# Gated cross-attention and feed-forward on one core: K and V of two heads projected together, a pipeline four units deep, and shared stage boundaries

## What was changed

K and V of both K/V heads of an iteration are projected in one pass over 512 weight columns, into two banks, in the first four of the eight steps (now called units), and kept; the last four units project q alone. The pipeline has four units from the projection of q to the output projection, and it no longer runs through empty units at the start. The first cell of rows is loaded, normalised and transposed alone, and the other three inside the first units. In the last quarter the iterations normalise, transpose and dot with the router's weights the rows of the feed-forward's first group, and the last iteration brings the first expert's weights and part of the second's instead of attention weights of a next one. The first group's first products stand between the last products of the attention. The feed-forward's loop is unrolled, and no group is prepared after the last.

```diff
-STEPS = 2 * CELLS
-NCELL = NIT * STEPS
+UNITS = 2 * CELLS
+NUNIT = NIT * UNITS
 PIECE = 512
-PIECES = 10
-RING = 5
-WCOLS = PIECES * PIECE
-
-SPLITS = [(0, 1, 2), (3, 4, 5), (6, 7), (8, 9)]
+RING = 4
+Q0, Q1, KV, O0, O1, SLOTS = 0, 4, 8, 12, 16, 20
+FIRST = 8
+TURNS = 20
+LATE = 12
 TILE = CH * NB * 2 * S
 VIS = int(S * 0.3)
 LN_EPS, RMS_EPS = 1e-5, 1e-6
...
+        ps_q, ps_kv, ps_tq, ps_s, ps_tp, ps_o, ps_y = (bank(n, 2 if n == "kv" else 1) for n in ("q", "kv", "tq", "s", "tp", "o", "y"))
+        ps_kv0, ps_kv1 = ps_kv[:, 0:512], ps_kv[:, 512:1024]
+        banks = [ps_q[:, :], ps_kv0, ps_kv1, ps_tq[:, :], ps_s[:, :], ps_tp[:, :], ps_o[:, :], ps_y[:, :]]
+        q_bank = [ps_kv1 if s in (5, 7) else ps_q[:, :] for s in range(UNITS)]
+        kv_all = ps_kv[:, :].rearrange("p (b k h d) -> p k b h d", b=NB, k=2, h=2)
...
+        def iterations(eng, body):
+            body(0, 0)
+            with eng.Fori(1, ITS) as it:
+                body(it, 0)
+            for q in range(1, QUARTERS - 1):
+                with eng.Fori(q * ITS, (q + 1) * ITS) as it:
+                    body(it, q)
+            with eng.Fori((QUARTERS - 1) * ITS, NIT - 1) as it:
+                body(it, QUARTERS - 1)
...
+            def load_piece(it, j):
+                n = FIRST + it * TURNS + j
...
+                elif last and j < 12:
+                    src = w1_v[:, j - 8, :]
+                elif last and j < 20:
+                    src = w2_v[:, j - 12 if j < 16 else 8 + j - 16, :]
+                elif last:
+                    src = out_rows(gp * (2 * GRP) + GRP + j - 20)
...
+            sp.dma_start(y[:, 0, :], x_rows[:, 0, :]).then_inc(x_in[0], 16)
+            sp.dma_start(ident, consts[:, 0:P]).then_inc(s_cst, 16)
+            for c in range(CH):
+                sp.dma_start(raw[:, c, :], wq_v[:, c, 0:PIECE]).then_inc(ld[c], 16)
...
+            for j in range(CH):
+                sp.dma_start(first_raw(4 + j), kv_src(j, 0)).then_inc(kv_in[j], 16)
+            sp.dma_start(y[:, CELLS + 1, :], c_rows[:, 1, :]).then_inc(c_in[1], 16)
+            for c in range(2, CELLS):
+                sp.dma_start(y[:, c, :], x_rows[:, c, :]).then_inc(x_in[c], 16)
+                sp.dma_start(y[:, CELLS + c, :], c_rows[:, c, :]).then_inc(c_in[c], 16)
...
+            for k in range(LATE):
...
+            ln_power(0)
+            for n in range(4):
+                first_low(n)
+            ln_power(1)
+            for n in range(4, FIRST):
+                first_low(n)
...
+                    for j in pieces_of(it, s):
+                        low_piece(it, j)
+                    if s == prep_stage(it, q):
+                        ln_power(it + CELLS)
+                    if s < CELLS:
+                        pool.wait_ge(k_eps, it * CELLS + s + 1)
+                        pow_(ssk[:, 2, :], ssk[:, 1, :], 2 * NB).then_inc(k_pow, 1)
...
-            def turn(it, src):
-                if src == 1:
-                    pe.wait_ge(xn_set, it + CELLS + 1)
-                    turn_into(ps_tq, xn, lat_t)
-                else:
-                    pe.wait_ge(crow_in, it * 16 + 16)
-                    turn_into(ps_tq, crow, ctx_t)
...
+            def turn_k(it, c):
+                pe.wait_ge(vlo_set, it * CELLS + c + 1)
+                pe.wait_ge(k_set, it * CELLS + c + 1)
+                for k in range(2 * NB):
+                    last = nc.tensor.transpose(ps_kv0[:, k * P:(k + 1) * P], khat[:, k // 2, k % 2, :], ident)
+                last.then_inc(tk_done, 1)
+
+            def project_kv(b, par, c_):
+                hi, lo = kvt_cell(kvt_hi, par, c_), kvt_cell(kvt_lo, par, c_)
                 rows = lambda t, c: t[:, c, b * 2 * S:(b + 1) * 2 * S]
-                return split_product(ps_kv[:, b * 2 * HD:(b + 1) * 2 * HD], [
-                    (rows(hi, c), rows(lo, c), wkv_at(w_hi, wpar, c), wkv_at(w_lo, wpar, c)) for c in range(CH)])
+                return split_product(ps_kv1 if b else ps_kv0, [
+                    (rows(hi, c), rows(lo, c), w_slot(w_hi, KV + c), w_slot(w_lo, KV + c)) for c in range(CH)])
...
+            def iteration(it, q):
+                start = isinstance(it, int) and it == 0
+                par, prep, p = q % 2, prep_stage(it, q), it + CELLS
+                for s in range(UNITS):
+                    i = it * UNITS + s
+                    if s == 0:
+                        if not start:
+                            pe.wait_ge(w_lo_set, it * TURNS)
+                            pe.wait_ge(lat_lo, (q + 1) * CELLS)
+                            pe.wait_ge(ctx_lo, p if q < QUARTERS - 1 else NIT)
+                    if s == CELLS:
+                        pe.wait_ge(w_lo_set, it * TURNS + 12)
+                    if start and s < CELLS:
+                        pe.wait_ge(lat_lo, s + 1)
+
+                    def turned_before():
+                        if s - 1 == prep + 2:
+                            pe.wait_ge(lat_lo, p + 1)
+                        if s - 1 == prep + 3 and q < QUARTERS - 1:
+                            pe.wait_ge(ctx_lo, p + 1)
+                        if since(it, s, 1):
+                            turn_q(i - 1)
+
+                    if 1 <= s <= CELLS:
+                        turned_before()
+                        project_q(i, s, par)
+                    else:
+                        if s == 5:
+                            pe.wait_ge(vlo_set, it * CELLS + CELLS)
+                            pe.wait_ge(k_set, it * CELLS + CELLS)
+                        elif since(it, s, 2):
+                            pe.wait_ge(q_set, i - 1)
+                        project_q(i, s, par, (lambda c: pe.wait_ge(w_lo_set, c + 1)) if start and s == 0 else None)
+                        turned_before()
+                    if start and s == 0:
+                        pe.wait_ge(xn_set, 2)
+                        turn_into(first_bank[1][1], first_xn[1], lat_t)
+                    if start and s in (1, 2):
+                        pe.wait_ge(c_in[s + 1], 16)
+                        wait(pe, ctx_lo, s if s == 2 else 1)
+                        turn_into(first_bank[0][s + 1], y[:, CELLS + s + 1, :], ctx_t)
+                    if 1 <= s <= CELLS:
+                        turn_k(it, s - 1)
+                    if s < CELLS:
+                        if s == 0:
+                            pe.wait_ge(w_lo_set, FIRST if start else it * TURNS + 4)
+                        if start:
+                            pe.wait_ge(ctx_lo, s + 1)
+                        project_kv(1, par, s)
+                        wait(pe, kT_set, it * CELLS + s)
+                        project_kv(0, par, s).then_inc(kv_done, 1)
+                    if start and s == 0:
+                        pe.wait_ge(c_in[1], 16)
+                        turn_into(first_bank[0][1], y[:, CELLS + 1, :], ctx_t)
+                        pe.wait_ge(xn_set, 3)
+                        turn_into(first_bank[1][2], first_xn[2], lat_t)
+                    if start and s == 1:
+                        pe.wait_ge(xn_set, 4)
+                        pe.wait_ge(lat_lo, 3)
+                        turn_into(first_bank[1][3], first_xn[3], lat_t)
+                    if s == prep + 2:
+                        pe.wait_ge(xn_set, p + 1)
+                        pe.wait_ge(qT_set, i)
+                        turn_into(ps_tq, xn, lat_t)
+                    if s == prep + 3 and q < QUARTERS - 1:
+                        pe.wait_ge(crow_in, it * 16 + 16)
+                        pe.wait_ge(qT_set, i)
+                        turn_into(ps_tq, crow, ctx_t)
+                    if since(it, s, 4):
+                        if s == 0:
+                            pe.wait_ge(w_lo_set, it * TURNS + 8)
+                        if s == CELLS:
+                            pe.wait_ge(w_lo_set, it * TURNS + 16)
+                        project_o(i - 4, (s - 4) % UNITS)
+                    if since(it, s, 3):
+                        weigh_v(i - 3, (s - 3) % UNITS)
+                    if since(it, s, 2):
+                        turn_p(i - 2)
+                    if since(it, s, 1):
+                        if 1 <= s <= CELLS:
+                            pe.wait_ge(kT_set, it * CELLS + s)
+                        scores(i - 1, (s - 1) % UNITS)
 
...
-            turn_h(0)
...
+            N = NUNIT
+            turn_q(N - 1)
+            pe.wait_ge(w_lo_set, FIRST + NIT * TURNS + 4)
+            project_o(N - 4, 4)
+            weigh_v(N - 3, 5)
+            turn_p(N - 2)
+            scores(N - 1, 7)
+            project_o(N - 3, 5)
+            weigh_v(N - 2, 6)
+            pe.wait_ge(lat_lo, NIT + CELLS)
+            up(0, 0, 0)
+            turn_p(N - 1)
+            project_o(N - 2, 6)
+            weigh_v(N - 1, 7)
+            up(0, 0, 1)
+            project_o(N - 1, 7)
+            up(0, 0, 2)
+            pe.wait_ge(exp_set, N)
+            pe.wait_ge(s_masks, 16)
+            strength_sums(0)
+            pe.wait_ge(qT_set, N)
+            up(0, 0, 3)
```

(207 more changed lines are left out.)

918 lines of the change are left out of this document (456 added, 462 removed).

## The program it belongs to

```python
# attention: 32 query heads, 8 K/V heads of 128 numbers, four query heads per K/V head
lat = layernorm(x);  kv = concat([ctx, lat], axis=1)          # (32, 128, 512)
q = rms_norm(heads(lat @ Wq), q_norm_w)
k = rms_norm(heads(kv @ Wk), k_norm_w);  v = heads(kv @ Wv)
p = softmax(q @ k.T / sqrt(128))
x = x + tanh(g_xattn) * (concat_heads(p @ v) @ Wo)
# feed-forward: tanh, gelu and silu experts of 512 x 512, two of the three picked for each batch
h = layernorm(x)
ratio = mean|h[:, 19:]| / (mean|h[:, :19]| + 1e-8)            # one number per batch
score = softmax(concat([h, ratio]) @ gate_w + gate_b)         # per row
out_e = act_e(h @ w1[e] + b1[e]) @ w2[e] + b2[e]
moe = sum of the two experts picked by the first row of a batch, weighted by each row's two top scores
x = x + tanh(g_ffn) * moe
```

## Where the time went without the edit

| what | value |
|---|---|
| time, median of 3 runs | 1768.19 us (1767.62 to 1769.85) |
| span of the profiled execution | 1768.1 us |
| TensorE products (PE) | 1732.8 us, 98% of the span |
| TensorE weight loads (PEld) | 1545.3 us, 87% |
| VectorE (DVE) | 1144.4 us, 65% |
| ScalarE (ACT) | 889.0 us, 50% |
| GpSimd (POOL) | 657.1 us, 37% |
| DMA | 114.61 MB, mean 65 GB/s |
| chain that ended last | PE 96%, DVE 3%, DMA 1% |

### One profiled run, no edit

One profiled execution on the slowest core, in us unless ns is written; L12 is line 12 of the kernel. 1 busy time (PEld: TensorE's weight loads), 2 busy tenths in 40 slices (PEclk: granted clock), 3 DMA queues, 4 the chain that ended last, 5 costly groups with the idle time before them and its releaser, 6 DMA issues.

```text
span 1768.1 us, 30942 instructions
## 1 busy us (share of the span) xinstructions
PE 1732.8 (98%) x10690; PEld 1545.3 (87%) x10690; DVE 1144.4 (65%) x2460; ACT 889.0 (50%) x2667; POOL 657.1 (37%) x621
## 2 busy tenths in 40 slices
PE   6999999999999999999999999999999997999998
PEld 5999999999999999899999999999999995888886
DVE  6666666666666666666666666666656568787786
ACT  5555555555555555555555555555555554222231
POOL 6444444444444444444444444444444442000000
PEclk9999999999999999999999999999999998999999
DMA  5222222222132222121322222222121222011000
GB/s 178 82 56 71 59 71 59 71 60 72 60 119 59 71 59 72 46 71 57 119 60 71 59 71 59 72 60 71 60 71 59 71 66 84 1 48 34 14 24 24
DMA packets 88569, 114.61 MB, mean 65 GB/s; under 512 B 8528, under 2 KB 41808, under 8 KB 88528
## 3 DMA queue, kind: packets, MB, share of 16 engines
q1 hardware_dynamic: 88528, 114.07, 21.2%
HBM read 107.75 MB, written 6.29 MB: 65 GB/s over the span
## 4 chain that ended last, share of the span: by engine, by line
PE 96%; DVE 3%; DMA 1%; issue 0%; ACT 0%; POOL 0%; DVEq 0%; SPq 0%; ACTq 0%; POOLq 0%
PE bank L846 27%; PE bank L844 27%; PE bank L845 27%; PE bank L900 6%; PE bank L877 3%; PE bank L890 3%; PE bank L892 2%; PE bank L851 1%; DVE work L684 1%; PE bank L975 0%; DMA y<-in_x 0%; DVE rows L629 0%; DMA raw<-in_L_ffn_w 0%; DVE kvt_lo L691 0%; DVE kvt_lo L543 0%
## 5 line engine op out<-in xcount | busy, mean ns | idle before, releaser
L844 PE MATMUL bank<-w_hi,kvt_hi 128*128 128x256 f32 (+1 forms) x1536 | 510.4, 332 | 3.6 <-DVE kvt_lo L543 1.9
L846 PE MATMUL bank<-w_hi,kvt_lo 128*128 128x256 f32 (+1 forms) x1536 | 491.0, 320 | 0.0
L845 PE MATMUL bank<-w_lo,kvt_hi 128*128 128x256 f32 (+1 forms) x1536 | 489.4, 319 | 0.0
L344 POOL TENSOR_TENSOR w_lo<-raw,w_hi 128x512 fp32r<-128x512 f32 x330 | 416.9, 1291 | 5.3 <-ACT w_hi L388 5.3
L339 POOL TENSOR_TENSOR ssq<-ssq,half 128x4 f32<-128x4 f32 x128 | 129.3, 1010 | 715.9 <-DVE ssq L564 715.8
L844 PEld LDWEIGHTS bank<-w_hi,kvt_hi 128*128 128x128 f32 x1536 | 291.4, 190 | 25.3 <-issue 4.3
L845 PEld LDWEIGHTS bank<-w_lo,kvt_hi 128*128 128x128 f32 x1536 | 291.4, 190 | 21.0
L846 PEld LDWEIGHTS bank<-w_hi,kvt_lo 128*128 128x128 f32 x1536 | 290.6, 189 | 20.4
L419 ACT ACTIVATE work<-bank,nmax 128x128 f32<-128x128 f32 x516 | 183.2, 366 | 147.4 <-DVE nmax L590 147.4
L396 ACT ACTIVATE parts<-bank 128x512 fp32r<-128x512 f32 x130 | 78.0, 600 | 333.7 <-PE bank L877 333.7
L844 PE MATMUL bank<-w_hi,parts 128*128 128x512 f32 x520 | 217.5, 418 | 5.7 <-DVE parts L573 5.7
(11 more groups left out here) (145 smaller groups left out, 3285.7 us busy)
## 6 DMA issues: line engine op xcount, KB each, us to landing
raw<-in_L_xattn_Wq SPq DMA_DIRECT2D x128, 256.0 KB, 2.9
raw<-in_L_xattn_Wo SPq DMA_DIRECT2D x128, 256.0 KB, 2.7
raw<-in_L_xattn_Wk SPq DMA_DIRECT2D x64, 128.0 KB, 2.3
raw<-in_L_xattn_Wv SPq DMA_DIRECT2D x64, 128.0 KB, 2.4
raw<-in_L_ffn_w SPq DMA_DIRECT2D x22, 256.0 KB, 2.8
y<-in_x SPq DMA_DIRECT2D x4, 1024.0 KB, 5.1
rows<-in_x SPq DMA_DIRECT2D x16, 256.0 KB, 3.1
rows<-in_ctx SPq DMA_DIRECT2D x16, 256.0 KB, 3.5
```

Of the source, the lines that this page charges most:

```text
L344: nc.gpsimd.tensor_tensor(w_piece(w_lo, par, j), raw[:, j % RING, :], as_fp32(w_piece(w_hi, par, j)), ALU.subtract).then_inc(w_lo_set, 1)
L844: mm(out, a_hi_, b_hi_, start=k == 0, stop=False)
L845: mm(out, a_hi_, b_lo_, start=False, stop=False)
L846: last = mm(out, a_lo_, b_hi_, start=False, stop=k == n - 1)
```

## Forecast, written ahead of the run

TensorE, back to back in the attention, was taken to bound the kernel. Savings of 28 + 9 + 6 + 11 + 3 + 2 = 59 us gave 1709 us; 3 us added for waits made 1712 us, range 1698 to 1732.

## Measured

Run time went down by 2.9%.

The changed kernel takes 1717.46 us (median of 4 runs, 1716.97 to 1720.35); the old one took 1769.02 us beside it. The ratio is 0.9707, 95% interval 0.9694 to 0.9721: 51.6 us less by the medians. The span of the profiled execution is 1716.0 us (1768.1 before). TensorE's busy time fell by 1732.8 - 1696.1 = 36.7 us and its idle time by 35.3 - 19.9 = 15.4 us.

The account below looks back on a forecast made before the run.

Parts of the forecast that it names:

- shorter stream of products: Attention, 128 units: wide K, V products and fewer switches save 0.26 us a unit, 33 us or nearer 28.
- two empty units: Attention: the two empty units that fill the old pipeline go, about 9 us less.
- rows of the last quarter: Idle last-quarter row preparation, the first group's turns and a group prepared after the last: about 6 us less.
- idle time at the hand-over: Between attention and feed-forward: the first feed-forward products can fill the drain, about 11 us less.
- end: Kernel's tail: the unused router dots leave it, about 3 us less.
- start, with the waits of its first units: Start: 2 to 3 us net gain; 3 us added for waits in the first units and at the hand-over.
- one switch less: Each attention unit: three switches from a transpose or score to a product become two, 0.08 us less.
- the 33 us: Attention: 0.26 us for each of 128 units, taken as nearer 28 because the second K, V half follows no switch.
- The counter-forecast: 64 units without K, V: softmax chains hold each up 1.1 us, 11 us lost, 1779 us; slower had chance 0.06.

## Afterwards

### Why the prediction was right

Forecast were 1712 us and 56 us less; measured were 1717.5 and 51.6. As forecast, the gain comes from a shorter stream of products on a TensorE that is never idle in the attention, and from closed holes at the borders of the stages; no single part makes it. The largest is the width of the K, V products: with each wide product made as two narrow ones again, and nothing else changed, an iteration took 89.60 us, the old kernel's 89.55, in place of 88.59, and the kernel 1734.8 us, 15 to 17 more (by the ratios to the old kernel beside each, and by the profiled spans).

| part | forecast, us less | found, us less | from |
|---|---|---|---|
| shorter stream of products, 16 iterations | 28 | 15.4 | 16 x (89.55 - 88.59), traces; run with narrow products |
| two empty units | 9 | about 9 | rows of the old trace, not tried alone |
| rows of the last quarter, transposes of the feed-forward's first group and of an unused fifth one | 6 | 6.6 | 4 x 0.49, 2.9 and 1.75, traces |
| idle time at the hand-over | 11 | 9.3 | 10.4 + 1.4 before, 2.5 after, traces |
| end | 3 | 3.3 | 6.6 - 3.3, traces |
| start, with the waits of its first units | 2, less 3 | 1.0 | 15.2 - 11.4 - 2.8, traces |
| a wait of 1.7 us at the old loop's turn | none | 1.7 | waits of the old trace |
| granted clock | none | about 5 | stretches at 0.50 in both traces |

These make about 51 of the 52.1 us between the two profiled spans. The clock was 0.79 over the old hand-over and 1.00 over the new: of the 6.8 us that the old one lost at 0.50, 1.1 are in the first group's transposes already (2.88 us for 16 transposes, 1.75 at full clock), and at the start the new kernel lost 0.6 us more than the old. This part isn't safe: in two runs that left the order of the new hand-over as it was (narrow products; transposes of the probabilities moved in every unit) the clock fell to 0.50 there for 3.4 and 6.8 us.

That the total came so near is in part luck. The stream was put 12.6 us too high, and the clock and the wait at the loop's turn, for which the forecast had no term, made up for about 7 of them.

**The stream was mis-sized.** The forecast had two terms for a unit: 0.18 us for 12 wide products in place of 24 narrow, and 0.08 us for one switch less (a product behind a transpose or a score). Measured are 0.96 / 8 = 0.12 us in all.

- The cost of a switch does not show. With the transposes of the probabilities moved so that every unit had one switch more, an iteration took 88.54 us and not 88.59 + 0.64. I had read the distance of two starts, 0.31 us behind transposes against 0.23 us, as a cost; but the first of the two products starts that much early by the trace: 0.35 us behind the start of four transposes that take 0.44 us ahead of a score.
- The narrow products were overpriced by the same misreading: of the 1.51 us of half a projection, 0.08 belonged to the transposes ahead, and it was counted for both halves before the 33 us were cut to 28. Inside a run, narrow products start 0.119 to 0.120 us apart and wide ones 0.228, so two narrow cost about 0.011 us more than a wide one; 96 such pairs in an iteration are 1.0 us, and the measured iteration says 0.96.

The Trainium skill (TensorE: Matmul & The Clock Gate, section Back-to-back issue gap) gives the distance of isolated products at full clock as columns / 2.4 ns + 2.5 ns, which would make a product that is split in two 2.5 ns dearer; in this stream it is 10.5 ns (1.01 us / 96), four times that, and the measurement decides.

**The hand-over was sized about right for a partly wrong reason.** The forecast was 11 us, because the feed-forward's first products fill the holes of the drain (the attention's last units, with no new one behind them); this step failed. With these products put behind the drain the kernel took 1719.9 us, 2 to 3 us more at most, and only 2.2 us of holes opened. In the old trace the drain had 6.8 us of holes, each ahead of a product or transpose that waited for the last units' softmax and splits; then came 3.5 us of idle time for the first group's rows (normalise, transpose, split) and 1.4 us for the router. So filling closed 2.2 us, the rest of the change closed 4.6 us in the drain and 4.9 us behind it, and a new hole of 2.3 us, for a weight piece from POOL, came in. In the changed kernel the rows, their router sums and the first expert's weights are ready before the attention ends, so the first product stands behind none of the late weight pieces (those of the feed-forward that are split after the attention's last). Where it was put behind the drain and made to wait for the twelve late pieces, it came 2.9 us later than without that wait and the kernel took 1724.2 us; behind 24 late pieces, 1739.9 us; with 24 late pieces awaited four at a time, 1732.0 us, there through a 9.5 us wait for the router. What the rows' chain alone cost was read from the old trace and not tried. That the deeper pipeline closed the 4.6 us of the drain is argued and not shown.

**Empty units, preparation and end**, forecast at 9, 6 and 3 us, were read off durations and came out so; of the empty units the pages show the work that is gone (1032 score products in the old kernel, 1024 in the new; 520 high-by-high products of the output projection and 512) and no run its price. **The start** was forecast at 2 to 3 us net, with up to 3 us of waits set against it, and gave 1.0: the weight pieces pass POOL one by one, and the first K, V product waits 2.9 us for the eighth.

**The counter-forecast**, 1779 us, was that units without K, V, with only about 8 us of TensorE work, would wait for their softmax chain. They don't: TensorE is busy in all of the 400 us from 300 to 700 us.

### What to carry to other kernels

Where TensorE is never idle, count products and not columns alone: the same K, V columns in half the products saved 1% of the time here. Price a group of instructions by the distance between two like marks a whole loop apart; distances of starts across a change of kind shift time from one to the other and invent a cost. At the border of two stages, look first for what the next stage's first product waits for (weights, normalised rows, a shared buffer) and prepare it ahead; interleaving the products themselves gave 2 to 3 us at most here.

### What the runs showed of the hardware

Splitting a weight piece on VectorE took 0.68 us alone and twice that, 1.36 us, beside POOL's split. From the timelines of DVE and POOL, in the kernel that waits for its 24 late pieces four at a time:

```profile
1446.36 0.68 DVE L824 TENSOR_TENSOR w_lo<-raw,w_hi 128x512 fp32r<-128x512 f32 x1
...
1450.23 1.36 DVE L824 TENSOR_TENSOR w_lo<-raw,w_hi 128x512 fp32r<-128x512 f32 x1 [3.19 <-ACT w_hi L548]
```

```profile
1449.76 1.29 POOL L453 TENSOR_TENSOR w_lo<-raw,w_hi 128x512 fp32r<-128x512 f32 x1 [5.99 <-ACT w_hi L548]
```

POOL's ends at 1451.05 us, and VectorE's, begun at 1450.23, at 1451.59, 0.54 us later. In the seven other overlaps of two such splits between 1440 and 1468 us of this trace VectorE's also ended 0.54 to 0.55 us behind POOL's, though it took from 1.22 to 1.79 us itself. The Trainium skill (SBUF — State Buffer, section SBUF: two separate sides) says that VectorE, with both inputs in SBUF, and GpSimd hold a shared port pair one at a time; the trace agrees, and the price is 0.68 us for a pair of splits that were meant to run side by side (1.11 us where the two began 0.05 us apart).

What a short hole does to the granted clock differed from run to run. Where the first product waited for the twelve late pieces, the products behind the 2.75 idle us ran 0.23 us apart from the second on, the full pace (2.4 GHz). Behind the same hole of 2.3 us, ahead of an output projection, the clock stayed at 1.00 in the changed kernel and was 0.50 for 3.4 us in the kernel with narrow K, V products. After 17.58 idle us the next products were about 0.43 us apart, the pace of 1.2 GHz.
